# Graph layer kernel: the logit groups of the setup one feature tile later, the row moments of tiles 6 to 29 ahead of the right attention weights, the shift product inside tile 8

### Which function is being tuned?

```python
xn = _layernorm(x, axis=-1)
feat_all = jnp.einsum('ni,rhid->rnhd', inputs, conv_weights)      # inputs = xn
feat_src_e = feat_all[edge_type, edge_src]
feat_dst_e = feat_all[edge_type, edge_dst]
el = jnp.sum(feat_src_e * attn_l[edge_type], axis=-1)
er = jnp.sum(feat_dst_e * attn_r[edge_type], axis=-1)
e = jax.nn.leaky_relu(el + er, negative_slope=LEAKY_SLOPE)
m = jax.ops.segment_max(e, edge_dst, num_segments=N_NODES)
...
h = jax.ops.segment_sum(alpha[..., None] * feat_src_e, edge_dst, num_segments=N_NODES)
```

### Which lines change?

`variance 1` (the moments of tiles 6 to 29) now stands before the right weights, `norm_factors` right behind them; the logit groups begin with tile 3 instead of tile 2 on both TensorE and ScalarE; the shift product moves from behind tile 7 to the middle of tile 8, after relation 3 and the transposes for tile 9.

```diff
-        STATIC_TILES, SHIFT_AFTER, ER_FROM = 10, 7, 2
+        STATIC_TILES, SHIFT_IN, ER_FROM = 10, 8, 3
...
             rows_to_gather(0)
+            dve.wait_ge(x_in[1], 16)
+            stats(X_SPLIT[1], NODE_TILES)
+            marks["variance 1"] = done[0]
             dve.wait_ge(attn_in[1], 16)
             for k in range(2):
                 then(dve.tensor_tensor(prod, conv[:, k, :, 0:HEAD_DIM], attn[:, 1], ALU.mult))
                 then(dve.tensor_reduce(conv_er[:, k], prod, AX.X, ALU.add))
             marks["dst weights"] = done[0]
-
-            dve.wait_ge(x_in[1], 16)
-            stats(X_SPLIT[1], NODE_TILES)
-            marks["variance 1"] = done[0]
+            norm_factors(X_SPLIT[1], NODE_TILES, 2)
             search_rows(PART_TILES, 2 * PART_TILES)
             rows_to_gather(1)
-            norm_factors(X_SPLIT[1], NODE_TILES, 2)
             search_rows(2 * PART_TILES, NODE_TILES)
...
                     if r == 3 and ahead:
                         transposes(t + 1, 1 - u)
+                    if r == 3 and isinstance(t, int) and t == SHIFT_IN:
+                        pe.wait_ge(setup_done, marks["firsts"])
+                        pe.wait_ge(logit_ready, ER_GROUPS)
+                        nc.tensor.matmul(psum[:, KIND_BANK, 0:NODE_TILES], ident[:, 1:P + 1], first_f[:], start=True, stop=False)
+                        nc.tensor.matmul(psum[:, KIND_BANK, 0:NODE_TILES - 1], from_first[:], first_f[0:1, 1:NODE_TILES],
+                                         start=False, stop=True).then_inc(shift_psum, 1)
...
                 tile(t, t % 2, True, 2 * (t - ER_FROM) if 0 <= t - ER_FROM < ER_GROUPS // 2 else None)
-                if t == SHIFT_AFTER:
-                    pe.wait_ge(setup_done, marks["firsts"])
-                    pe.wait_ge(logit_ready, ER_GROUPS)
-                    nc.tensor.matmul(psum[:, KIND_BANK, 0:NODE_TILES], ident[:, 1:P + 1], first_f[:], start=True, stop=False)
-                    nc.tensor.matmul(psum[:, KIND_BANK, 0:NODE_TILES - 1], from_first[:], first_f[0:1, 1:NODE_TILES],
-                                     start=False, stop=True).then_inc(shift_psum, 1)
```

### Where does the old version spend its time?

The page is one execution under the profiler, slowest core; times in us unless marked ns, Lnnn a source line. Parts: engine busy times, 40 slices in busy tenths (PEclk is TensorE's granted clock), DMA queues, the critical chain, the costliest instruction groups (busy, mean ns, idle before and its releaser), DMA issues. The chain is left out here.

```text
span 1846.1 us, 23867 instructions
## 1 busy us (share of the span) xinstructions
PE 1570.2 (85%) x6596; PEld 1122.5 (61%) x6597; DVE 1303.4 (71%) x2737; ACT 499.9 (27%) x1201; POOL 970.3 (53%) x1022
## 2 busy tenths in 40 slices
PE   6999990677788787898989899988998999699998
PEld 4888880444456565565656566656666666466665
DVE  8446999676766676676767777765666655756996
ACT  2644440232322222222223222211111110333322
POOL 3434006577777777777777777757666671000000
PEclk9999995798989898899999999999999999799999
DMA  9965665344444343434443444324333330101000
GB/s 356 416 210 221 262 251 190 84 109 108 107 108 106 106 109 105 106 104 107 107 108 107 107 107 109 105 77 107 100 91 95 95 93 10 49 1 56 14 28 27
DMA packets 77240, 219.57 MB, mean 119 GB/s; under 512 B 30445, under 2 KB 37660, under 8 KB 71308
## 3 DMA queue, kind: packets, MB, share of 16 engines
q0 software_dynamic: 47552, 130.52, 26.2%
q1 hardware_dynamic: 25037, 54.49, 8.4%
q10 hardware_dynamic: 4608, 34.08, 4.5%
HBM read 164.82 MB, written 54.21 MB: 119 GB/s over the span
## 5 line engine op out<-in xcount | busy, mean ns | idle before, releaser
L726 POOL DMA_INDIRECT rows_mem<-features,feat_idx x945 | 899.3, 952 | 466.3 <-issue 281.7
L1085 PE MATMUL psum<-rows_mem,work 128*128 128x260 f32 x2760 | 739.8, 409 | 84.3 <-DVE rows_mem L822 46.0
L1085 PEld LDWEIGHTS psum<-rows_mem,work 128*128 128x128 f32 x2760 | 520.0, 199 | 224.7 <-DVE rows_mem L822 68.0
L822 DVE TENSOR_TENSOR rows_mem<-rows_mem,psum 128x3900 f32<-128x3900 f32 x63 | 264.2, 4194 | 0.0
L836 DVE SCALAR_TENSOR_TENSOR work<-psum,block_base,dst_f 128x1920 f32<-128x1920 f32 x92 | 203.6, 2213 | 36.9 <-issue 36.5
L591 PE MATMUL psum<-rows_mem 128*128 128x260 f32 x960 | 226.2, 391 | 1.8 <-ACT rows_mem L493 1.3
L591 PEld LDWEIGHTS psum<-rows_mem 128*128 128x128 f32 x960 | 182.4, 194 | 28.9 <-ACT rows_mem L493 1.5
L1133 PE MATMUL psum<-work,misc 128*128 128x512 f32 x240 | 122.6, 635 | 4.5
L1432 PE MATMUL psum<-xft,w 128*128 128x384 f32 x320 | 112.2, 511 | 8.3 <-ACT hid L1390 7.8
L1443 PE MATMUL psum<-w,hid 128*128 128x256 f32 x480 | 111.6, 386 | 0.0
L981 ACT COPY pass_t<-psum 4x256 f32<-4x256 f32 x63 | 22.8, 362 | 301.2 <-PE psum L1050 301.2
(11 more groups left out here) (211 smaller groups left out, 1774.7 us busy)
## 6 DMA issues: line engine op xcount, KB each, us to landing
features<-rows_mem ACTq DMA_DIRECT2D x30, 1040.0 KB, 5.0
heads_of_runs<-work SPq DMA_DIRECT2D x1, 15120.0 KB, 72.0
work<-heads_of_runs SPq DMA_DIRECT2D x9, 1680.0 KB, 8.3
rows_mem<-features,feat_idx POOLq DMA_INDIRECT x945, 2.8
out<-y_all SPq DMA_DIRECT2D x5, 640.0 KB
x_res<-in_x SPq DMA_DIRECT2D x1, 3072.0 KB, 13.4
acc<-in_edges SPq DMA_DIRECT2D x1, 2362.5 KB, 51.3
rows_mem<-in_conv ACTq DMA_DIRECT2D x2, 1040.0 KB, 8.1
```

What stands on the lines that cost most here:

```text
L726: pool.indirect_dma_start(out=rows[0:real, u, c], out_offset=None, in_=features, in_offset=bass.IndirectOffsetOnAxis(ap=feat_idx[0:real, n ...
L822: dve.tensor_tensor(row4, row4, hc(ex).rearrange("p h c -> p c h").unsqueeze(3).to_broadcast([P, CHUNK_COLS, HEADS, HEAD_COLS]), ALU.mult) ...
L1085: last = nc.tensor.matmul(psum[:, bank, 0:ROW], onehot[:, z, c], rows[:, u, c], start=(c == 0), stop=(c == CHUNK_COLS - 1))
```

### What were the times without the change?

| what | value |
|---|---|
| time, median of 3 runs (lowest, highest) | 1843.02 us (1837.16, 1847.53) |
| the profiled execution: its time, its span | 1847.97 us, 1846.1 us |
| granted TensorE clock over that span | 0.933 |
| busy: TensorE, VectorE, GpSimd, ScalarE | 85%, 71%, 53%, 27% |
| first and last scatter of logits on GpSimd start (L436) | 120.35 us, 162.34 us |
| load of the first pieces is issued (L404) | 164.47 us |
| first scan of the first piece starts (L358) | 172.76 us |
| last copy of a feature tile on ScalarE starts (L493) | 279.51 us |
| first gather of the main loop starts (L726) | 286.33 us |
| VectorE leaves the last piece and starts on the main loop (L761) | 326.26 us |

### What did the forecast say?

The prediction took the shift product to set the end of the setup, with everything behind hanging on it. Its 3.6 us earlier start gave 1843.0 - 3.6 = 1839.4 us; it predicted 1839.5 us, range 1832 to 1846 us.

### Faster or slower?

The kernel needs nearly the same time, 0.3% less.

The changed kernel takes 1837.37 us (median of 20 runs, 1833.60 to 1842.67) against 1843.76 us of the kernel before (20 runs beside them, 1837.01 to 1848.38). The ratio is 0.997, with a 95% interval of 0.9959 to 0.9981, so some 5.5 us less (the two medians lie 6.4 us apart). The profiled execution has a span of 1840.8 us against 1846.1 us.

What follows compares the result with a forecast made beforehand.

Steps and rivals of the forecast that it cites:

- the place of the shift product: End of the setup: half a tile (3.67 us) behind the logits, start near 114.5 instead of 118.05 us, gain 3.6 us.
- it passes through undiminished: Behind the shift product: the 3.6 us gained pass through scatters and VectorE pieces unchanged.
- The earlier end of the feature tiles: Setup: feature tiles end about 7 us earlier, which only brings forward main-loop gathers that do not bound its start.
- the path to the last logits: Setup: first logit products near 50 to 52 us in tile 3, unchanged pace, last logits at about 110 us again.
- the wait for the moments: Tile 2: TensorE's 4.44 us wait in front of the first logit products is removed, so tile 2 runs plain.
- the late wait for a store near 98 us: Tiles with logit groups: this wait stays, as the five tiles keep their pace.
- The moments moved forward: Setup: moments of tiles 6 to 29 end about 9.3 us sooner, so the root finds them ready.
- the slip: VectorE: first edges come about 2 us later, at some 106 us, as the second search waits for the root.
- The strongest way to a slower kernel: Row gathers start 2 us later, land some 15 us later; first edges near 120 us, shift product 2 us later, 1845 us.

### Why was the prediction right, and where a step of it was not?

The prediction said 1839.5 us, 3.6 us less than before, from one term: the shift product, which everything behind it hangs on, would stand half a tile behind the last logits instead of a whole one. The time was 1837.37 us, ratio 0.997 (0.9959 to 0.9981), so some 5.5 us less.

**The main cause is the place of the shift product, and its size was right.** In eleven traces it follows the last logit copy by 7.99 to 8.00 us where it stands behind its tile (five), and by 4.48 to 4.49 us where it stands inside (six). The difference is 3.5 us, the matmuls of relations 4 to 7 of one tile. With the product moved to the middle of tile 7 and nothing else changed, the kernel took 1838.01 us against 1841.3 us, ratio 0.9985 (0.9975 to 0.9995).

**That it passes through undiminished was right.** From the product to the start of the main loop on VectorE it was 208.2 us before and 207.6 us after, and 207.5 to 208.7 us in all eight traces of whole kernels; from there to the end it was 1519.8 us before and 1520.4 us after. The earlier end of the feature tiles does not carry the gain, as the prediction said: with the logit groups and the moments moved but the product behind its tile, the last feature tile was copied at 268.42 us and the main loop started at 323.33 us; with the product alone moved, the copy came 9.3 us later (277.71 us) and the main loop 3.5 us sooner (319.81 us).

**The step that failed is the path to the last logits.** The prediction held that without the wait for the moments tile 2 would run plain, that the first logit products would stand near 50 to 52 us, in tile 3, and that from there the groups would keep their pace, the late wait for a store near 98 us included. The products came at 55.9 us, and between 53.0 and 57.6 us in all seven traces with the later groups. The wait for the moments, 4.44 us in front of the products, had hidden another: the store of tile 0 has to leave its half of the table before tile 2 is written. It was issued at 32.3 us and ScalarE got past it at 44.7 us; before, the moments came at 48.0 us and nobody saw it. It costs TensorE 1.6 to 3.9 us in tile 2. Behind the two longest of these waits (2.70 and 3.94 us) the next 20 matmuls also took 6.34 instead of 4.65 us, at a granted clock of 0.76 from 45 to 52 us against 1.00 in the five other traces. Without the wait and this slowing the products would stand at 51.1 to 52.4 us, an estimate from the seven traces: little but these two was missing from the forecast of 50 to 52 us.

The pace did not stay the same either. From the first logit products to those of the eighth of the ten groups it is 39.4 us in all seven traces with the later groups, and 42.3 to 43.3 us in the four with the groups from tile 2 on: those start behind a wait in mid tile and in the slow clock (the granted clock was 0.50 from 49 to 54 us). From there to the last copy it is 12.7 us where no store is late (92.36 to 105.05 us with the moments put back). So the last logits, without a late store, come at 104.6 to 105.4 us before, and between 105 and 109.7 us after (estimates, where a store was late). Then there is the late store near 98 us, which adds 0 to 5.5 us to either kernel. The products of the eighth and the ninth group, in the kernel before:

```profile
91.87 1.42 PE L578 MATMUL psum<-conv_er,rows_mem 128*128 128x32 f32 x12
...
99.44 2.56 PE L578 MATMUL psum<-conv_er,rows_mem 128*128 128x32 f32 x12 [1.91 <-ACT rows_mem L483]
```

And in the kernel after:

```profile
95.35 1.42 PE L577 MATMUL psum<-conv_er,rows_mem 128*128 128x32 f32 x12
...
101.00 1.53 PE L577 MATMUL psum<-conv_er,rows_mem 128*128 128x32 f32 x12
```

In the profiled pair three terms add up to the 1.77 us by which the last logits came sooner (108.29 instead of 110.06 us): the first products were 6.35 us later, the pace up to the eighth group gave back 2.87 us, and the stretch from there to the last copy, with its late store, took 12.94 us instead of 18.19 us. The prediction had the last logits near 110 us from an unchanged date of the first products and an unchanged pace; neither held, and that its number came within 2 us is luck. The rows of two stretches show both ends, first of the kernel before (us, then busy us of TensorE, its weight loads, VectorE, ScalarE and GpSimd, then granted clock, DMA share, GB/s):

```profile
45.00:60.00 15.00, 10.56 (x52) 9.36 (x52) 14.55 (x60) 7.70 (x18) 5.68 (x7) 0.77 1.02 413
...
95.00:110.00 15.00, 13.09 (x64) 11.29 (x63) 5.11 (x21) 5.98 (x13) 0.00 (x0) 0.77 0.26 104
```

And of the kernel after:

```profile
45.00:60.00 15.00, 12.87 (x63) 10.87 (x64) 9.07 (x27) 8.42 (x19) 1.47 (x1) 0.89 1.02 422
...
95.00:110.00 15.00, 15.00 (x94) 13.30 (x93) 5.11 (x21) 9.28 (x21) 0.00 (x0) 1.00 0.45 177
```

In the second stretch the kernel after met its late store with 0.71 us of waiting on ScalarE and kept the full clock (1.00), where the kernel before waited 2.64 us and worked at 0.77. Together 3.50 + 1.77 = 5.27 us is the whole difference of the two spans. Whether the same 1.77 us is what the 20 runs have over 3.6 us is not shown: they have no trace each.

**This second term is not a property of the change that can be relied on.** The same full change, timed again on another chip beside the kernel before, had a ratio of 0.9992 (0.998 to 1.0005), its last logits at 109.46 us behind a late wait of 2.57 us. With the groups and the moments moved but the product left behind its tile, the ratio was 1.0007 (0.9997 to 1.0017). With the main loop and the feed-forward left out, the full change was at 337.67 us against 339.92 us, with two of its five runs above the latter, and with the product behind its tile at 343.80 us: there the groups and the moments cost 3.9 us. With three quarters of the zero fill left out, which takes the late wait away, the full change came level with the kernel before (1841.0 and 1840.3 us). Which way this term falls goes by when two stores land and what the clock does behind each wait; why that differs from execution to execution was not found.

**The moments moved forward were worth nothing that these runs show.** The prediction gave them a part: the root finds its moments ready. It does, but it would with the old order too: put back behind the right weights, the root still started with no wait (50.34 us), and the kernel took 1839.21 us against 1841.3 us, ratio 0.9991 (0.998 to 1.0002), not told apart from the full change when it was timed again (0.9992). What they cost is a wait of 5.72 us of VectorE for the root and first edges at 106.0 us instead of 100.1 us with the moments put back (103.3 us in the kernel before). The prediction had them near 106 us and off the path, and both were right, though the slip was 2.8 us and not about 2.

**The strongest way to a slower kernel did not come.** The row gathers, started later, were to land 15 us later and make the first edges late. The last of them let VectorE on at 101.08 us instead of 98.29 us, 2.8 us later, and the first edges still had 6.6 us to spare.

On the stores: in the stretch from 25 to 125 us of the kernel before, with the DMA engines full until 95 us, a store of 1,040 KB took 10.6 us from issue to landing (median of 8), against 5.0 us over the whole kernel (median of 30); with three quarters of the fill left out it was 5.3 us in the same stretch (median of 9). The Trainium skill, "DMA: Bandwidth & Descriptors", section "Issuing engines are not separate DMA queues", says that transfers started by ScalarE, SyncE or GpSimd end up on the same 16 DMA engines and interleave. By that rule, the store of a feature tile shares them with the zero fill although another engine issued it; the trace agrees.

### What carries over to other kernels?

A product that a whole chain hangs on belongs right behind its last input in the list of its engine, not at the next tidy boundary: half a tile of unrelated work in between was 3.5 us of 1843, in every trace. Before counting a removed wait as gained, ask what the engine would have met next: the wait of 4.4 us for the moments had covered one for a store, and 1.6 to 3.9 us of waiting stayed. Where an effect is a quarter of a per cent and a later stage swings by more, cut that stage off or compare the stretches of the traces, and take more than one trace of each kernel: one pair here showed a gain of 1.8 us that others took back.

### What did the runs show of the hardware?

A short wait of TensorE can cost several times its length. With the main loop and the feed-forward left out, after 0.80 us of idling in the kernel before the next logit group came at its normal distance (5.8 us); in the full change, after 1.43 us, it came 9.2 us later, and the four matmuls that follow took 2.08 us instead of 1.12 us. The granted clock shows it. The windows of this cut-off full change, from 98 us on:

```profile
98.00:104.00 6.00, 4.57 (x20) 3.75 (x19) 2.10 (x9) 3.23 (x8) 0.00 (x0) 0.71 0.51 208
104.00:109.00 5.00, 5.00 (x22) 4.27 (x20) 3.01 (x13) 2.15 (x5) 0.00 (x0) 0.67 0.00 0
```

TensorE is busy for the whole of the second stretch and still has a mean clock of 0.67: it works part of it at the lower of its two levels, 1.2 and not 2.4 GHz. Not only the length counts. With the product alone moved to the middle of tile 7, a wait of 0.86 us was enough for a distance of 7.5 us; in the full change timed again, a wait of 1.84 us, longer than the 1.43 us above, cost no more than that (7.5 us).

Leaving out three quarters of the zero fill, 11 MB of writes, did not shorten the landing of the first store of a feature tile (in the full change its reader waited until 46.3 us instead of 44.7 us). The load of the edge data, queued behind the fill, moved up into its place, issued at 13.6 us instead of 49.4 us; the DMA engines were as full up to 45 us (0.92 against 0.93) and only later emptier (0.56 against 1.01 from 60 to 95 us).
